# An announced closing branch at the head of the attention loops of four engines

## The chip, the cores and the metric

The kernel runs on one core of a Trainium2 chip. The metric is device time in microseconds (us) of one execution. Before the change the median of three runs is 5063.49 us (5063.31 to 5064.97).

## What is computed

One layer of a language model over 16 sequences of 256 tokens with 256 features, in float32: an embedding lookup, an attention layer, and a mixture of eight experts. The attention is a delta rule with a state S of 128 x 128 for each sequence and each of 8 heads. Cut to what matters:

```python
q = l2norm(silu(conv(x @ Wq))); k, v = likewise, 3 of each a token
def step(S, inp):                     # over the 256 tokens
    S = S * exp(gt)
    for i in range(3):
        kS = einsum('bhd,bhde->bhe', ki, S)
        S = S + bi * (ki * (vi - kS))
    return S, einsum('bhd,bhde->bhe', qt, S)
o = rmsnorm(o) * silu(x @ Wg)
h = h + o @ Wo
```

The experts follow: each token goes to the best of 8 experts with a capacity, through two matrices with a GELU between them.

## The kernel before, in words

The kernel is written engine by engine: in every stage each engine has its own program, and semaphores alone order them. Four stages stand one behind the other with a barrier between them: `embed` (lookup, layer norm, transposes, gates), `attention`, `project_and_route`, and `experts` with `combine`. Nothing outside `attention` is touched.

`attention` cuts the 256 tokens into 8 chunks of 32 (that is 96 rows of keys, 3 a token). An item is one head with one chunk, for all 16 sequences at once; there are 64 items, head by head. For an item TensorE projects 7 tiles (keys, query, values) out of the normed input (L567), ScalarE evicts each one twice out of PSUM (`raw` at L724 and, times the last tap of the convolution, `cv` at L725), VectorE adds the other three taps (L838), and ScalarE applies the SiLU (L749). The grams of the keys (L580) go to VectorE, which builds the triangular system `up` (L853 to L883). The system's inverse is put together from blocks of 12 in three levels (L627 to L656); the blocks themselves are inverted on VectorE after a trip through DRAM. Then come the products with the state (L663), the solve (L674), the output (L683), the update of the state (L689 on TensorE, L1009 on VectorE) and the mean square of the output (L693), by which ScalarE (L816) and VectorE (L845, L847) scale it. GpSimd gates the output (L1039), SyncE stores it.

The items overlap: while item `it` is solved, the grams and the system of item it + 1 and the projections of item it + 2 are made. The order of the projections and transposes among the rest is written out by hand (`PRE` and `SLOTS`, the "stream"): each goes through one of two PSUM banks of `pj`, so TensorE can be two such steps ahead of ScalarE's evictions and no more.

The loops: TensorE, ScalarE, VectorE and GpSimd each run the helper `pairs` (L459), a hardware loop of 32 passes over a body with two items written out (u = 0 and u = 1), so the back edge comes after every second item. Its counter, its closing compare-and-branch and the first steps of its registers stand in the profile under line 461. SyncE has a loop of its own over the 8 heads. What the four engines do first in a pass:

- TensorE (body from L595) waits for the last SiLU and for the state, and makes 16 grams, four for each of four PSUM banks: on `wa_`, `wb_` and the two halves of `tb`. Each takes two matmuls, so 8 matmuls stand on `wa_`, 8 on `wb_` and 16 on `tb`. Then it goes into the stream, whose first step is a projection (4 matmuls of L567).
- VectorE starts with `halo` (L825), which carries the last three columns of `raw` over to the next chunk, and goes on with the system.
- ScalarE waits for the first projection and evicts it (L724).
- GpSimd makes a mask for the decay (L1020).

At the end of a pass TensorE's last step is L693, VectorE's the last part of the state (L1009), ScalarE's the square root of L816.

The waits at the head of TensorE's body:

```python
pe.wait_ge(S["silu"], (it + 2) * TT)
pe.wait_ge(S["state"], it * 4 + 2)
for g in grams(it + 1, 1 - u):
    if g == 2:
        pe.wait_ge(S["rt"], it + 1)
    elif g < 2:
        pe.wait_ge(S["state"], it * 4 + 3 + g)
stream(PRE)
```

Of the kernel before, what the change touches and what calls it, by code (L numbers as in the profile page):

```python
# [25 lines left out]
IT = H * NC_  # L26
# [365 lines left out]
def attention(nc, t, head, ident, o_dram, sem):  # L392

    with ExitStack() as ctx:
# [63 lines left out]

        def pairs(eng, body):  # L459

            with eng.Fori(0, IT // 2) as i:
                for u in range(2):
                    body(i * 2 + u, u)

# [85 lines left out]
        def _(pe):  # L550
# [43 lines left out]
            def body(it, u):  # L594
# [98 lines left out]
                pe.matmul(rms_ps, t["one_d"][:, :], osq[:, :], start=True, stop=True).then_inc(S["rms"], 1)  # L693

            pairs(pe, body)

        @block.scalar
        def _(act):
# [64 lines left out]
            def body(it, u):  # L763
# [52 lines left out]
                act.activation(rt[:, :], rms_ps, ACT.Sqrt, bias=t["eps_rms"][:, :]).then_inc(S["rt"], 1)  # L816

            pairs(act, body)

        @block.vector  # L820
        def _(dve):
# [143 lines left out]
            def body(it, u):  # L965
# [39 lines left out]
                for g in range(4):  # L1005
# [6 lines left out]
                    ins.then_inc(S["state"], 1)  # L1012

            pairs(dve, body)
            scale_outputs(IT)

# [570 lines left out]
```

## Time and profile before

| | |
|---|---|
| median of three runs | 5063.49 us |
| the profiled execution | 5063.5 us |
| its span, first to last instruction | 5061.8 us |
| TensorE (PE) busy | 4486.2 us, 89% |
| VectorE (DVE) busy | 3277.1 us, 65% |
| ScalarE (ACT) busy | 2726.9 us, 54% |
| GpSimd (POOL) busy | 880.5 us, 17% |
| mean granted clock of TensorE | 0.896 |

Busy time counts the instructions that work on data. Register steps, branches and semaphores are run by an engine's sequencer, which can be ahead of its engine; they aren't counted as busy, and in the rows below their engine carries a q (PEldq, DVEq). TensorE stands there twice, as PE for the matmuls and PEld for the loads of their weights. An idle time that the profile puts down to "issue" is one in which the engine waited for no semaphore that the profile shows: its sequencer had not yet handed it the instruction. The granted clock is 1.0 at 2.4 GHz and 0.5 at 1.2 GHz.

### The profile page before, as it was taken

The page shows a single profiled execution, that of the slowest core. Times are in us where ns is not written, and L with a number is a line of the kernel's source. Part 1 is how long each engine was busy: PE and PEld are TensorE (multiplying, and loading weights), DVE is VectorE, ACT ScalarE, POOL GpSimd, SP SyncE. Part 2 cuts the span into 40 slices and gives each one's busy share as a digit, 9 for nine tenths or more (in the row PEclk, how much of TensorE's full clock was granted, in tenths as well). Part 3 has the DMA queues.
Part 4 walks back from the last instruction along what each step waited for, and adds up shares of the span by engine and source line. Part 5 has one row for each costly group of instructions (what it writes and reads, how often), then busy time and mean ns, then how long its engine had stood idle before and what let it go on. Part 6 is the DMA issues. An engine that isn't in the chain of part 4 may idle for free. (4 is left out here: it accounts for less than half of the span.)

```text
span 5061.8 us, 90250 instructions
## 1 busy us (share of the span) xinstructions
PE 4486.2 (89%) x31444; PEld 3554.8 (70%) x31444; DVE 3277.1 (65%) x7389; ACT 2726.9 (54%) x5407; POOL 880.5 (17%) x713
## 2 busy tenths in 40 slices
PE   2799999999999999999999999999999999987994
PEld 1577777777777777777777777777777777775773
DVE  5777777766677767677666777777766677643111
ACT  2655555565566555555656655555665665532220
POOL 3111111111111111111111111111111111112002
PEclk8899888899899989888998998988988889888997
DMA  3000100000001000010001000100000000043222
GB/s 128 7 12 12 19 12 12 12 18 12 12 12 19 14 12 11 12 20 12 10 12 20 13 12 11 18 13 12 11 17 13 12 12 18 12 150 116 91 84 79
DMA packets 496407, 140.03 MB, mean 28 GB/s; under 512 B 419873, under 2 KB 480801, under 8 KB 495361
## 3 DMA queue, kind: packets, MB, share of 16 engines
q1 hardware_dynamic: 484992, 114.09, 11.0%
q0 software_dynamic: 4608, 12.59, 0.8%
q8 instruction: 328, 5.37, 0.4%
q10 hardware_dynamic: 6272, 6.29, 0.4%
q14 instruction: 207, 1.69, 0.1%
HBM read 76.17 MB, written 56.32 MB: 26 GB/s over the span
## 5 line engine op out<-in xcount | busy, mean ns | idle before, releaser
L567 PE MATMUL pj<-xnT,w_h 128*128 (+1 forms) x1848 | 961.2, 646 | 229.4 <-ACT cv L725 224.3
L838 DVE SCALAR_TENSOR_TENSOR cv<-raw,cw,cv 128x512 f32<-128x512 f32 x1386 | 1133.5, 822 | 34.0 <-ACT cv L725 1.4
L724 ACT COPY raw<-pj 128x512 f32<-128x512 f32 x462 | 273.1, 591 | 867.2 <-PE pj L567 820.2
L567 PEld LDWEIGHTS pj<-xnT,w_h 128*128 128x128 f32 x1848 | 329.7, 198 | 532.1 <-ACT cv L725 276.7
L999 DVE SCALAR_TENSOR_TENSOR xs<-tb,sm,xs 96x128 f32<-96x128 f32 x512 | 138.8, 339 | 481.3 <-PE tb L663 480.9
L1027 POOL TENSOR_TENSOR edx<-edx,qmask 96x512 f32<-96x512 f32 x66 | 82.8, 1254 | 1571.4 <-ACT sdn L718 1571.4
L733 ACT ACTIVATE kd<-pj,sm 96x128 f32<-96x128 f32 x1024 | 287.3, 364 | 87.7 <-PE pj L571 87.7
L1039 POOL TENSOR_TENSOR og<-rt,gate 128x512 f32<-128x512 f32 x65 | 105.2, 1618 | 1260.2 <-DVE rt L847 1260.2
L725 ACT ACTIVATE cv<-pj,cw 128x512 f32<-128x512 f32 x462 | 317.0, 686 | 0.0
L737 ACT ACTIVATE xs<-pj,sm 96x128 f32<-96x128 f32 x1024 | 287.1, 366 | 0.0
L567 PE MATMUL pj<-xnT,w_g 128*128 x256 | 214.0, 984 | 81.1 <-ACT sdn L718 81.1
L683 PE MATMUL ta<-up,xs 128*128 128x32 f32 x2048 | 245.0, 280 | 0.0
L683 PEld LDWEIGHTS ta<-up,xs 128*128 128x128 f32 x2048 | 244.2, 199 | 0.0
L571 PEld LDWEIGHTS pj<-ident,vq 128*96 128x96 f32 x1024 | 120.8, 126 | 140.2 <-issue 140.2
L845 DVE RECIPROCAL rt<-rt 128x512 f32<-128x512 f32 x65 | 217.2, 3342 | 0.3 <-ACT rt L816 0.3
L663 PEld LDWEIGHTS tb<-state,kq 128*128 128x128 f32 x1024 | 174.5, 256 | 56.6 <-issue 56.6
L571 PEld LDWEIGHTS pj<-ident,kq 128*96 128x96 f32 x1024 | 123.6, 134 | 122.5 <-issue 122.2
L1073 POOL TENSOR_TENSOR osq<-osq,qsq 128x512 f32<-128x512 f32 x64 | 81.8, 1278 | 701.6 <-ACT osq L810 701.6
L980 DVE TENSOR_TENSOR p<-wa_,lmask 48x384 f32<-48x384 f32 (+1 forms) x128 | 70.0, 547 | 195.4 <-PE wa_ L627 195.4
L749 ACT ACTIVATE kq<-cv 128x512 f32<-128x512 f32 x264 | 193.9, 816 | 2.6 <-DVE cv L838 2.6
L627 PE MATMUL wb_<-zt,up 96*96 96x48 f32 x2048 | 194.9, 248 | 0.0
L627 PE MATMUL wa_<-zt,up 96*96 96x48 f32 x2048 | 189.8, 246 | 0.0
(275 smaller groups left out, 9842.9 us busy)
## 6 DMA issues: line engine op xcount, KB each, us to landing
o_dram<-og SPq DMA_DIRECT2D x64, 256.0 KB, 3.5
o_in<-o_dram SPq DMA_DIRECT2D x64, 256.0 KB, 4.9
zd_dram<-zl SPq DMA_DIRECT2D x65, 144.0 KB, 2.2
ud_dram<-up SPq DMA_DIRECT2D x520, 9.0 KB
zt<-zd_dram SPq DMA_DIRECT2D x520, 9.0 KB
w1s<-in_L_ffn_w SPq DMA_DIRECT2D x8, 1024.0 KB, 6.4
w2s<-in_L_ffn_w SPq DMA_DIRECT2D x8, 1024.0 KB, 9.8
w_h<-in_w_heads SPq DMA_DIRECT2D x9, 896.0 KB, 4.9
```

What stands on the lines that cost most here:

```text
L567: mm = pe.matmul(bank, w, src, start=(h2 == 0), stop=(h2 == KD_ - 1))
L571: mm = pe.transpose(bank[0:R, j * HD:(j + 1) * HD], src[:, 4 * a + j, :], ident[:, :])
L627: mm = pe.matmul(GW[g][0:R if lev > 0 else R // 2, j * R // 2:(j + 1) * R // 2], lhs, lo_hi(zt, lev, 0)[:, b], start=True, stop=True)
L663: mm = pe.matmul(KSB[g][:, j * HD:(j + 1) * HD], kq[:, u, b, :], state[:, b, :], start=True, stop=True)
L683: mm = pe.matmul(o_ps[:, b * C:(b + 1) * C], xs[:, b, :], up[:, u, b, R:], start=True, stop=True)
L724: act.copy(raw[:, tile, :, CS - 1:], bank)
L725: ins = act.mul(cv[:, tile, :, :], bank, cw[:, tile, CS - 1:CS])
L733: ins = act.mul(kd[:, b, :], bank[0:R, j * HD:(j + 1) * HD], sm[:, u, 3, b:b + 1])
L737: ins = act.mul(xs[0:R, b, :], bank[0:R, j * HD:(j + 1) * HD], sm[:, u, 4, b:b + 1])
L749: act.activation(dst, cv[:, tile, :, :], ACT.Silu).then_inc(S["silu"], 1)
L838: dve.scalar_tensor_tensor(out=cv[:, tile, :, :], in0=raw[:, tile, :, i:i + C], scalar=cw[:, tile, i:i + 1], in1=cv[:, tile, :, :], op0=AL ...
L845: dve.reciprocal(rt[:, :], rt[:, :]).then_inc(S["rr"], 1)
```

## The change

The helper `pairs` builds its loop through the program's general loop call, for the one engine that calls it, and asks there for `hint_back_edge`. The loop then has one instruction more at the head of its body, ahead of everything else: a branch hint that names the loop's closing compare-and-branch and where that goes. The number of passes, the bodies and the semaphores stay as they are. SyncE's loop doesn't go through `pairs` and isn't changed.

```diff
         def pairs(eng, body):
 
-            with eng.Fori(0, IT // 2) as i:
+            with nc.Fori(0, IT // 2, engines=[eng.engine], hint_back_edge=True) as i:
                 for u in range(2):
                     body(i * 2 + u, u)
```

## Rows read from the trace of the kernel before

**Rows 1.** The page's first line: the span.
```profile
span 5061.8 us, 90250 instructions
```

**Rows 2.** Windows, one item each: length, busy (count) by engine, PEclk, DMA share, GB/s.
```profile
4380.50:4445.10 64.60, 61.22 (x455) 49.27 (x454) 46.91 (x109) 38.26 (x79) 10.69 (x8) 0.89 0.09 14
...
318.08:386.71 68.63, 61.73 (x455) 48.62 (x454) 46.85 (x109) 40.84 (x81) 11.71 (x9) 0.90 0.08 11
...
2981.08:3048.74 67.66, 61.67 (x455) 49.74 (x454) 47.15 (x110) 40.79 (x81) 11.71 (x9) 0.90 0.08 12
...
1249.66:1318.66 69.00, 63.24 (x455) 49.86 (x454) 46.84 (x108) 40.81 (x81) 11.71 (x9) 0.88 0.08 12
```

**Rows 3.** Timeline of TensorE in mid-pass: start, length, engine, line, operation.
```profile
1052.16 1.02 PE L693 MATMUL tb<-osq,one_d 128*128 128x512 f32 x2
1053.02 1.03 PE L580 MATMUL wa_<-kq 128*96 128x128 f32 x8
...
1056.51 1.88 PE L567 MATMUL pj<-xnT,w_h 128*128 x4
```

**Rows 4.** Timeline of TensorE across a back edge; brackets: idle time ahead of it.
```profile
983.59 1.02 PE L693 MATMUL tb<-osq,one_d 128*128 128x512 f32 x2
984.89 1.11 PE L580 MATMUL wa_<-kq 128*96 128x128 f32 x8 [0.27 <-issue]
...
987.86 1.55 PE L580 MATMUL tb<-kq 128*96 128x128 f32 x12 [0.55 <-issue]
989.25 1.88 PE L567 MATMUL pj<-xnT,w_h 128*128 x4
```

**Rows 5.** Waits: who waited for what, us in total, times, longest.
```profile
DVE raw L825 <- issue: 61.1, 31, 2.2
...
PE tb L580 <- issue: 16.6, 31, 0.9
```

**Rows 6.** The loops' branches (L461), whole span: ns min/median/max, first and last start.
```profile
L461 PEldq COMPARE_BRANCH  x32: 83/3500/3902, 315.0 to 4442.3; - x32
...
L461 DVEq COMPARE_BRANCH  x32: 55/63/69, 317.9 to 4445.0; - x32
...
L461 ACTq COMPARE_BRANCH  x32: 40/45/55, 318.8 to 4445.8; - x32
```

**Rows 7.** The same line, 980 to 989 us: branches and each body's first register step.
```profile
L461 PEldq COMPARE_BRANCH  x1: 3340/3340/3340, 981.3 to 981.3; - x1
...
L461 DVEq COMPARE_BRANCH  x1: 63/63/63, 983.9 to 983.9; - x1
...
L461 PEldq FUSED_REGOPS  x1: 59/59/59, 984.7 to 984.7; - x1
...
L461 DVEq FUSED_REGOPS  x1: 74/74/74, 986.7 to 986.7; - x1
```

**Rows 8.** Timeline of TensorE across the first and the last of 31 taken back edges.
```profile
317.64 1.02 PE L693 MATMUL tb<-osq,one_d 128*128 128x512 f32 x2
...
323.10 1.45 PE L567 MATMUL pj<-xnT,w_h 128*128 x3
...
4311.29 1.02 PE L693 MATMUL tb<-osq,one_d 128*128 128x512 f32 x2
...
4316.50 1.88 PE L567 MATMUL pj<-xnT,w_h 128*128 x4
```

**Rows 9.** ScalarE at the head of a body (timeline), and its table loads (by line).
```profile
991.35 1.28 ACT L724 ACT_TABLE_LOAD   x1 [6.01 <-PE pj L567]
...
L724 ACT ACT_TABLE_LOAD  x32: 1283/1283/1283, 193.2 to 4318.6; - x32
...
L753 ACT ACT_TABLE_LOAD  x33: 1283/1283/1283, 152.9 to 4325.4; - x33
```

**Rows 10.** Timeline of VectorE behind the end of its loop.
```profile
4446.45 3.35 DVE L845 RECIPROCAL rt<-rt 128x512 f32<-128x512 f32 x1 [0.32 <-ACT rt L816]
```

**Rows 11.** DMA queues, 990 to 1110 us: packets, MB, share of 16 engines.
```profile
q8 instruction: 8, 0.13, 0.4%
```

## The prediction

> **What bounds the kernel now.** I read the trace in the order whole, one pass of the loop, the seam between two passes. The span is 5061.8 us [rows 1]; the profiled execution took 5063.5, the median of the three runs is 5063.49, so the sum below is made against 5063.5 and needs no correction. The attention loop fills 4.2 ms of it: 32 passes of two items each. I cut the stretch from the first to the last rms matmul of L693 (the last matmuls of an item) into 63 halves, one for each item. They come in two kinds. An item in the middle of a pass takes 64.60 us, with TensorE busy for 61.2 of them: TensorE bounds it. An item that begins behind a taken back edge takes 67.66 to 69.00 [rows 2]. Over all halves the means are 64.70 (32 of them) and 68.43 (31), so the seam and what follows from it costs 3.73 us a pass. That difference is what the change can touch, and the next question is how much of it is the branch.
>
> Laid side by side from L693 to the first projection matmul of L567, the two kinds differ in two places. In mid-pass the row goes through in 1056.51 - 1052.16 = 4.35 us [rows 3]. Behind the back edge near 984 us it takes 989.25 - 983.59 = 5.66 [rows 4]: the gram matmuls of L580 start 0.44 late (1.30 us behind L693 instead of 0.86), and after 20 of them the array stops again: the last 12 of the 16 on tb stand apart, behind 0.55 us of idle time. What is left of the 1.31, 0.87, goes with this second stop, its slow restart included. It is put down to "issue", 31 times, once for each taken back edge [rows 5]. VectorE has the same: its first instruction of the body, L825, waits on nothing but "issue" 31 times, 61.1 us or 1.97 each [rows 5].
>
> The sequencers say why. TensorE's compare-and-branch lasts 3500 ns by the median, and 83 ns the one time it is not taken; ScalarE's, whose loop body is short, lasts 45 [rows 6]. Near 984, TensorE branches at 981.3 and takes up the next instruction at 984.7; VectorE branches at 983.9 and goes on at 986.7 [rows 7]. Both wait for code: the head of their body is no longer at hand when they jump to it.
>
> **The change part by part.** Four engines (not SyncE) get one instruction at the head of the body, which announces the closing branch. No work, tile or semaphore moves.
>
> TensorE, the part that pays. If the head's code is there when the branch comes, the 3.4 us of [rows 7] shrink to about the 83 ns of [rows 6]. The array doesn't gain 3.4, since the sequencer runs ahead of it: it had reached the branch at 981.3, while the array was busy to 984.6 (L693 [rows 4]). What the array gains is the first stop. The second goes too by my reading: the stretch of code behind the head is asked for only after the head runs; that would then be 3.3 us earlier, while the array gets to this point 0.44 earlier at most. The row L693 to L567 then takes the 4.35 of mid-pass. Near 984 that is 5.66 - 4.35 = 1.31; at the first back edge 323.10 - 317.64 - 4.35 = 1.11, at the last 4316.50 - 4311.29 - 4.35 = 0.86 [rows 8]. Over all 31 the mean is 1.306 (0.77 to 2.02). So 31 x 1.306 = 40.5 us.
>
> Is it on the path? Yes: what follows at the head is a chain in which ScalarE waits for TensorE's first projection (6.01 us idle before L724 [rows 9]) and TensorE then for ScalarE's eviction. ScalarE has nothing else to be late with, and VectorE, which would be late next, is itself let go 1.97 us earlier [rows 5]. That VectorE gain has no price of its own, but without it VectorE would eat part of TensorE's.
>
> What stays in these halves: a table load of 1283 ns at L724 and one at L753, 32 and 33 in all, so one of each for a pass [rows 9]. The first stands wholly on the chain just named. The announcement doesn't touch them, so the halves don't come down to 64.7.
>
> The announcing instruction. No row shows it. Its nearest kin are the sequencer's own register steps at 59 and 74 ns [rows 7]; between nothing and 32 x 74 ns = 2.4 us. I take nothing: TensorE's sequencer is 3.3 us ahead of the array there, ScalarE sits idle for 6.01 us right behind it [rows 9]. Without that cover it costs the 2.4 on the engine that bounds.
>
> The exit. The last branch isn't taken, and what was announced is then the wrong place. TensorE's 83 ns could become 3.5 us, unseen: 4442.3 and 3.5 end at 4445.8, ahead of L845 below, which the rest of the stage waits for. VectorE's last branch at 4445.0 plus the 2.8 us of [rows 7] gives 4447.8, where L845 now starts at 4446.45 [rows 6, 10]; L845 heads the chain to the last store, so this costs 1.4 us once (bounds: 0 and 2.8).
>
> Sum: 5063.5 - 40.5 + 1.4 = **5024.4**.
>
> A rule against row: the rows put 3500 ns on TensorE's branch and 45 on ScalarE's. The Trainium skill, page "Advanced Engine Details and Errata", section "Control Flow Timing", gives a compare-and-branch about 108 ns whatever the engine; as an estimate by that page 31 branches hold 3.3 us in all, and the result would be 5060, no change that can be told. The measured 3500 ns decides against it.
>
> **The rivals.**
>
> More comes back. Of the 3.73 us, the stops are 1.31 and the table load at L724 1.28; the remaining 1.14 is L753's load and the granted clock. The same instructions took 67.66 in one half and 69.00 in another, at a mean granted clock of 0.90 and 0.88 [rows 2], with stretches at 1.2 instead of 2.4 GHz. If an array that no longer stops at the head is granted the clock of the shortest half every time, another 68.43 - 67.66 = 0.77 us a pass comes: 5024.4 - 24 = 5001. Against: stretches at 1.2 GHz occur in mid-pass halves too (0.89 there), and 64.60 hardly moves. By the other sign, halves like the longest would give 5024.4 + 31 x 0.57 = 5042; I keep both within the range.
>
> Half of it. Only the jump is prepared, and the code behind the head is still late for the array: the second stop (0.87 near 984) stays, the gain is 31 x 0.44 = 13.6, and 5063.5 - 13.6 + 1.4 = 5051. For: nothing in the trace shows when the second stretch of code would be asked for. Against: the 3.3 us of lead.
>
> Nothing. The announcement stands at the very head, a whole pass (some 133 us) ahead of its branch. If it is acted on there and then, the head is at hand anyway, and by the branch it has gone as now: 5063.5 plus up to 2.4, so 5064.
>
> Slower. The announced head is held for the whole pass, and takes the room in which the next stretch of code is made ready now. Queue q8, which I take for that of TensorE (its body is by far the longest), fetches 8 pieces of code between 990 and 1110 us of one pass [rows 11], none of which stops the array now. If each did, as the one behind the head does (0.87), the pass would gain 0.44 at the branch and lose 8 x 0.87 = 6.96: 5063.5 + 31 x 6.5 = 5265. It decides from the first such stop a pass on, as one costs twice what the first stop gives back. For: code is fetched all through a pass, so the body doesn't stay and room is short. Against: an engine that takes in 8 pieces without one stop of its array has some lead to lose. The Trainium skill, page "Runtime: NRT & Kernel Launch", section "Instruction fetch mechanics", says that the instruction memory is only two lines and that a taken branch out of this window stalls for a fetch; by that rule a held head would leave a single line, which is this rival. The stall agrees with TensorE's 3500 ns, the number of lines is not in any row here.
>
> **How the numbers follow.** Both stops gone 0.58 (5024), more comes back 0.18 (5001), half of it 0.08 (5051), nothing 0.09 (5064), slower 0.07 (5265). A measurement of this kernel can tell about 0.2%, 10 us, from no change. The first three lie more than that below 5063.5: faster 0.84; same 0.09; slower 0.07. The range goes from 4995, a little under the second case (the clock could give a little more than the shortest half showed), to 5051, the third; outside lie the last two cases and the tail of the clock, together just under 0.2. The exit's and the announcement's bounds move it by 2 us and lie inside.
>
> **What would show it.** Right: in the profile after, TensorE's compare-and-branch of L461 falls from 3500 to some 100 ns, the "issue" wait before L825 and that before L580 on tb are gone, the 16 matmuls on tb stand in one piece behind the back edge, L693 to L567 takes 4.35 there too, and the halves behind a back edge last about 67.1 us. Both table loads are still there. Wrong: branches that still last 3 us (nothing); a first stop gone with the second in place (half); new "issue" waits in the middle of the body (slower); or all stops gone and halves still at 68.4, which would mean that ScalarE or VectorE held the chain all along.

## The result, and the profile after

The changed kernel takes 5072.69 us (median of 20 runs, 5068.0 to 5075.1), the kernel before beside it 5064.51 (20 runs, 5063.06 to 5066.74). The ratio is 1.0016, 95% interval 1.001 to 1.0022: no gain, and a loss at the edge of what I said can be told from no change (0.2%). The two profiled spans differ by 9.1 us [rows 1]:

```profile
span 5070.9 us, 90378 instructions
```

The announcement does what it says. Line L461 again (ns min/median/max, first and last start):

```profile
L461 PEldq BRANCH_PREFETCH_HINT  x32: 36/36/45, 172.1 to 4309.6; - x32
...
L461 DVEq BRANCH_PREFETCH_HINT  x32: 39/39/56, 187.5 to 4312.1; - x32
...
L461 PEldq COMPARE_BRANCH  x32: 87/370/411, 315.2 to 4443.1; - x32
```

TensorE's branch falls from 3500 ns [rows 6] to 370, the hint itself costs 36. Both waits of [rows 5] are gone. TensorE's timeline across the back edge near 984 us (start, length, line, operation; brackets: idle ahead and releaser):

```profile
983.83 1.02 PE L693 MATMUL tb<-osq,one_d 128*128 128x512 f32 x2
...
986.43 1.91 PE L580 MATMUL tb<-kq 128*96 128x128 f32 x16
988.18 1.88 PE L567 MATMUL pj<-xnT,w_h 128*128 x4
989.90 0.60 PE L571 MATMUL pj<-ident,vq 128*96 128x128 f32 x4
992.81 3.68 PE L567 MATMUL pj<-xnT,w_h 128*128 x4 [2.31 <-ACT cv L725]
```

The 16 matmuls on tb are one piece, and L693 to L567 takes 988.18 - 983.83 = 4.35 us, the mid-pass value [rows 3], where it took 5.66 [rows 4]. The next line is the answer to where the time went: the second projection, the same four matmuls, lasts 3.68 us. In the kernel before, behind the same 2.31 us of waiting for the same eviction, it lasted 1.98 (its TensorE timeline):

```profile
993.88 1.98 PE L567 MATMUL pj<-xnT,w_h 128*128 x4 [2.31 <-ACT cv L725]
```

That is the granted clock. Windows of the changed kernel (columns as in [rows 2], PEclk third from the end): two halves behind a back edge, one in mid-pass, and the stretch of that projection.

```profile
984.26:1052.16 67.90, 62.88 (x455) 50.25 (x454) 47.21 (x109) 40.86 (x81) 11.71 (x9) 0.87 0.08 11
1116.89:1185.63 68.74, 62.88 (x456) 49.20 (x454) 47.01 (x109) 40.87 (x81) 11.71 (x9) 0.88 0.08 11
1052.16:1116.89 64.73, 60.08 (x455) 48.55 (x454) 47.01 (x109) 38.29 (x79) 11.69 (x9) 0.92 0.13 26
...
992.80:996.50 3.70, 3.69 (x6) 1.48 (x7) 3.70 (x13) 0.97 (x4) 0.00 (x0) 0.54 0.02 4
```

and the kernel before in its stretch of that projection:

```profile
993.80:996.50 2.70, 2.42 (x8) 1.15 (x8) 2.70 (x12) 1.64 (x7) 0.00 (x0) 1.00 0.03 9
```

A granted clock of 0.54 is nearly all at 1.2 GHz, 1.00 is 2.4. It is no accident of one pass. The second projection behind a back edge lasts over 2.5 us in 3 of 31 passes before and in 31 of 31 after (mean 2.14 and 3.42). Counted from the second matmul of L693, the means over the 31 are: first projection 5.23 us before and 3.92 after, third projection 13.26 and 13.24. What the head gives is lost again within ten microseconds. The halves behind a back edge last 68.30 by the mean (68.43 before), those in mid-pass 64.83 (64.70), and the loop from the first to the last L693 is 4192.04 us long (4191.74). The clock records of the trace add up to 925 us at 1.2 GHz in the loop, against 836 before. An array at half speed for 89 us more loses some 44 us, as an estimate that takes it as busy throughout, and 40.5 were gained.

Of the 9.1 us, 8.5 stand behind the loop: the router stage (from the load of wo_s to that of xe) takes 188.36 us instead of 185.23, the expert stage (to the combine) 367.84 instead of 362.47. Among the waits of the changed kernel that the kernel before doesn't have there are these three (us in total, times, longest):

```profile
ACT hT L1470 <- issue: 30.0, 1, 30.0
...
PEld hp L1440 <- ACT hT L1470: 4.2, 1, 4.2
...
DVE st L1326 <- issue: 1.7, 1, 1.7
```

In the router stage VectorE stops for 1.69 us ahead of L1326. TensorE, which waits for VectorE's xc, then runs at the lower clock once more, as its timeline shows, first after and then before the change:

```profile
4515.30 1.82 PE L1248 MATMUL tp<-ident,xc 128*128 128x128 f32 x8 [2.17 <-DVE xc L1334]
4516.92 2.88 PE L1225 MATMUL pr<-wo_s,o_in 128*128 128x256 f32 x8
```
```profile
4513.28 1.09 PE L1248 MATMUL tp<-ident,xc 128*128 128x128 f32 x8 [0.51 <-DVE xc L1334]
4514.20 1.89 PE L1225 MATMUL pr<-wo_s,o_in 128*128 128x256 f32 x8
```

TensorE is idle for 1.66 us more, and (1.82 - 1.09) + (2.88 - 1.89) = 1.72 us slower: together that is a little over the stage's 3.1. In the expert stage a DMA issue on ScalarE's sequencer holds up the activation behind it; ScalarE's timeline after and before:

```profile
4703.03 4.96 ACTq L1474 DMA_DIRECT2D ye_dram<-ye  x1
4708.13 2.00 ACT L1470 ACTIVATE hT<-hp,b1s 128x384 f32<-128x384 f32 x4 [30.04 <-issue]
```
```profile
4697.21 0.47 ACTq L1474 DMA_DIRECT2D ye_dram<-ye  x1
4697.90 0.58 ACT L1470 ACTIVATE hT<-hp,b1s 128x384 f32<-128x384 f32 x1 [23.31 <-PE hp L1440]
```

Counted from the stage's start (4645.00 and 4641.38), that activation comes at 63.1 instead of 56.5 us.

### The profile page after: what moved, and what is told of

The parts are those of the page before. It is cut to its first block and busy times, and to the rows that moved or that the text cites. A ratio compares the mean times of both kernels' runs of the same rounds, so it can differ in the third digit from the quotient of the medians.

```text
span 5070.9 us, 90378 instructions
## 1 busy us (share of the span) xinstructions
PE 4519.7 (89%) x31444; PEld 3571.7 (70%) x31444; DVE 3280.5 (65%) x7389; ACT 2730.5 (54%) x5407; POOL 881.9 (17%) x713
## 5 line engine op out<-in xcount | busy, mean ns | idle before, releaser
L567 PE MATMUL pj<-xnT,w_h 128*128 (+1 forms) x1848 | 1004.6, 671 | 222.7 <-ACT cv L725 217.6
L724 ACT COPY raw<-pj 128x512 f32<-128x512 f32 x462 | 273.6, 592 | 908.5 <-PE pj L567 842.5
L567 PEld LDWEIGHTS pj<-xnT,w_h 128*128 128x128 f32 x1848 | 338.6, 203 | 540.1 <-ACT cv L725 272.2
L567 PE MATMUL pj<-xnT,w_g 128*128 x256 | 212.2, 976 | 84.9 <-ACT sdn L718 84.9
L845 DVE RECIPROCAL rt<-rt 128x512 f32<-128x512 f32 x65 | 217.2, 3341 | 0.3 <-ACT rt L816 0.3
```

Of the source, the lines that this page charges most:

```text
L567: mm = pe.matmul(bank, w, src, start=(h2 == 0), stop=(h2 == KD_ - 1))
L724: act.copy(raw[:, tile, :, CS - 1:], bank)
L845: dve.reciprocal(rt[:, :], rt[:, :]).then_inc(S["rr"], 1)
```

## The experiments

My theory after the two traces was that the clock takes the gain, because the array does the head faster and then stands, waiting for ScalarE's evictions. Rivals: that VectorE or ScalarE holds the chain, that the announcement of one engine harms another, and, behind the loop, that only the shift of the code by an instruction matters. Loops are measured from the first to the last L693; "the edge" is the back edge. The kernel before ran beside each group: 5064.8, 5065.13, 5064.74 and 5065.27 us.

**One engine alone.** TensorE (pe_only), VectorE (dve_only), ScalarE (act_only), and GpSimd (pool_only):

```diff
-            with nc.Fori(0, IT // 2, engines=[eng.engine], hint_back_edge=True) as i:
+            with nc.Fori(0, IT // 2, engines=[eng.engine],
+                         hint_back_edge=eng.engine in (mybir.EngineType.PE,)) as i:
```

> The announcement on TensorE alone. Theory (clock): TensorE's stops at the head are gone as with all four, L693 to the first L567 takes 4.35 us behind a back edge, and the second projection of L567 runs at 1.2 GHz and takes 3.7 us instead of 2.0, so the halves behind a back edge stay at 68.2 to 68.5 us and the loop is worth less than 10 us either way. Rival (another engine takes the gain): VectorE, which still waits 1.97 us for its code, now holds the chain, and the second projection comes late at full clock. Behind the loop: if TensorE's own announcement does the damage there, its first closing branch in the expert loop lasts 3.2 us again and part of the 8.6 us stays; VectorE's wait before L1326 (1.7 us) and ScalarE's before L1470 (30 us, some 7 of them new) should be gone.

> The announcement on VectorE alone. Both theories: TensorE's branch lasts 3.5 us as before, its two stops are there, L825 no longer waits (0 instead of 61.1 us), and nothing in the loop comes of it: halves of 68.4 and 64.7 us, loop within 5 us of before. Behind the loop: if VectorE's own announcement costs something there, its wait before L1326 (1.7 us) is back and the stage of the router is about 2 us longer, and the rest of the 8.6 us is gone.

> The announcement on ScalarE alone, whose body needed no code fetched before. Both theories: nothing changes in the loop (within 5 us). Behind the loop: if ScalarE's own announcement is what makes it wait in the expert loop, the wait of L1470 on issue (30 us, once) is there and the kernel is 4 to 7 us slower than before; if it isn't, the kernel is within 2 us of before.

> GpSimd alone announces its branch. The 5.4 us that the expert stage became longer with all four announcements (362.47 to 367.84) came with none of TensorE's (362.36), VectorE's (362.43) and ScalarE's (364.20) alone, but for 1.7 us. If GpSimd's brings the rest, the expert stage is near 366 us here, the loop and the router stage stay (4191.7 and 185.2), and the total is near 5068. If it takes several announcements together, all stages are as before and the total is 5064 to 5066.

The loops and stages are those of each kernel's profiled execution, in us.

| announces | us (10 runs each) | ratio, interval | loop | router | experts |
|---|---|---|---|---|---|
| none (profile of before) | | | 4191.74 | 185.23 | 362.47 |
| TensorE | 5064.69 | 1.0, 0.999 to 1.0009 | 4191.31 | 185.39 | 362.36 |
| VectorE | 5067.42 | 1.0005, 0.9996 to 1.0015 | 4191.34 | 188.79 | 362.43 |
| ScalarE | 5065.82 | 1.0002, 0.9992 to 1.0012 | 4190.79 | 185.35 | 364.20 |
| GpSimd | 5063.68 | 1.0, 0.999 to 1.001 | 4191.84 | 185.11 | 362.36 |

TensorE's announcement alone takes away both of its stops (first projection at 3.92 in all passes), gains nothing, and has the second projection at 1.2 GHz in 31 of 31 passes. Its TensorE timeline:

```profile
988.54 1.88 PE L568 MATMUL pj<-xnT,w_h 128*128 x4
990.25 0.60 PE L572 MATMUL pj<-ident,vq 128*96 128x128 f32 x4
993.17 3.40 PE L568 MATMUL pj<-xnT,w_h 128*128 x4 [2.31 <-ACT cv L726]
```

So what takes the gain back is not another engine's announcement, nor VectorE's late head: the second projection starts 1.31 us earlier, as with all four, and only its own length grows. VectorE's alone makes the router stage 3.6 us longer, and GpSimd's does nothing. I had expected 4 to 7 us from ScalarE's alone if the wait at L1470 were its doing; it brings 1.7.

**Filling the wait.** If the clock takes the gain, work for the array in the idle stretch should release it. Nine matmuls of the identity with itself, into a part of PSUM that nobody reads before it is written again: with all four announcements (warm), with none (warm_before), with TensorE's alone (pe_warm).

```diff
-                stream(PRE)
+                stream(PRE[0:2])
+                if u == 0:
+                    for j in range(9):
+                        pe.matmul(ta[:, 1, 0:P], ident[:, :], ident[:, :], start=True, stop=True)
+                stream(PRE[2:])
```

> The change on all four engines, and in the first item of each pass 9 matmuls of the identity by itself into a part of PSUM that nobody reads, put between the first pair of steps of the stream and the second, where the array sat idle for 2.3 us before the slow projection. Theory (clock): the array isn't idle ahead of the second projection, which then runs at full clock (2.0 us instead of 3.7); the halves behind a back edge come down by 1.3 to 1.7 us to about 66.7, the loop by 40 to 50 us, and the kernel to about 5025. Rival (the pass is held elsewhere): the second projection may run at full clock, but the time shows up again further down in the half, which stays at 68.3; kernel 5068 to 5076. Second rival (the fill itself is in the way): the second projection starts later than 8.55 us behind L693.

> The kernel before (no announcement, TensorE's two stops in place) with the same 9 idle matmuls between the first and the second pair of the stream. Theory (the change's gain of 1.3 us a pass is real and the clock takes it back): the second projection ran at full clock here already in most passes, so the fill has little to give, the row from L693 to it stays at 13.2 us, and the kernel stays some 30 to 45 us above its like with the announcement (about 5035 to 5065 against 4999). Rival (the fill alone makes the gain, the announcement has no part in it): the kernel comes down as far as with the announcement, to within 10 us.

> The announcement on TensorE alone, with the 9 idle matmuls. Theory: the loop is as short as with all four announcing (4137 us from the first L693 to the last, against 4192), and behind the loop the stages are as long as before (the router 185.3, the experts 362.4 us), so the kernel lies 8 us under the one with all four: about 5000, the fastest so far. Rival (VectorE's announcement is needed once the array no longer loses the time): the loop is 10 us longer or more, and VectorE's wait before L825 stands on the path.

| filled | us | ratio, interval | loop | halves behind the edge | us at 1.2 GHz |
|---|---|---|---|---|---|
| all announce | 5008.36 (4 runs) | 0.9881, 0.986 to 0.9902 | 4137.46 | 66.25 | 799 |
| none | 5056.45 (10) | 0.9984, 0.9975 to 0.9994 | 4188.64 | 68.28 | 809 |
| TensorE | 4972.13 (4) | 0.9813, 0.9796 to 0.9829 | 4102.56 | 65.47 | 628 |

The last three columns are of the profiled executions, which took 5018.76, 5062.44 and 4977.24 us; the four of warm took 4996 to 4999 twice and 5018 to 5019 twice. The fill without an announcement is worth 0.16%, the announcement without the fill nothing, both together up to 1.87%. Between none and all four announcing, both filled, the us at 1.2 GHz are nearly the same (809 and 799); the first projection comes 1.40 us earlier, which over 31 passes is 43 of the 51 us between the two loops. So the head's gain is real once the second projection keeps its 1.98 us. TensorE's timeline of pe_warm shows the filled gap and the projection behind it at full speed:

```profile
974.44 0.60 PE L572 MATMUL pj<-ident,vq 128*96 128x128 f32 x4
974.87 2.17 PE L619 MATMUL ta<-ident 128*128 128x128 f32 x18
977.35 1.98 PE L568 MATMUL pj<-xnT,w_h 128*128 x4 [0.30 <-ACT cv L730]
```

This is the version that beats both kernels, by more than I had expected (about 5000 us). Its halves behind the edge are 2.96 us shorter than those of the kernel before. 1.46 of that is there at the first product of the inverse, which starts 18.18 us behind the start of L693 instead of 19.64: the head's gain, kept. The other 1.50 comes later in the half, which now has 8.48 us at 1.2 GHz instead of 13.76. I hadn't planned that half of the gain, and no run shows why it comes: it is luck. VectorE's announcement isn't needed here. In warm the halves behind the edge alternate between 64.7 and 67.9, so that it has the later gain in every other one only; why all four announcing are worse than TensorE alone inside the loop stays open.

**Shortening the wait instead (pe_table).** With TensorE's announcement, a square root nobody needs brings ScalarE's table back early, so that the table load at L724 [rows 9] leaves the chain.

```diff
+                if u == 0:
+                    act.activation(spare[:, :], t["eps_rms"][:, :], ACT.Sqrt)
```

> The announcement on TensorE alone, no fill; ScalarE takes a square root of one column at the head of each pass, so that its table is loaded while it has nothing to do, instead of at L724 with TensorE waiting. Theory: both table loads (at L724 and at L753) are gone from the chain, the array is idle for 1.0 instead of 2.3 us ahead of the second projection, which starts at 7.3 us behind L693 as in mid-pass; if the shorter idle time keeps the clock up, the halves behind a back edge come to about 65 us and the kernel to about 4965; if the clock drops all the same, to about 5010. Rival (table loads cost nothing, the chain is elsewhere): 5060 to 5065.

Measured 5098.25 us (4 runs), ratio 1.007, 1.0053 to 1.0087: slower, and my expectation missed. The head itself became that of mid-pass: the wait ahead of the second projection fell from 2.31 to 1.03 us and the projection ran in 1.98. But a new stop came behind it. The first product of the inverse now starts 16.56 us behind the start of L693, as in mid-pass, and the next one needs `p`, which VectorE makes; VectorE does not announce here and still waits for its code at the head (rows of the waits, then TensorE's timeline):

```profile
DVE raw L829 <- issue: 61.5, 31, 2.3
...
PE wa_ L648 <- DVE p L984: 56.2, 32, 2.0
```
```profile
1010.03 2.02 PE L648 MATMUL wa_<-p,yc 48*96 48x48 f32 x16 [1.76 <-DVE p L984]
1011.85 2.76 PE L648 MATMUL wb_<-p,yc 48*96 48x48 f32 x16
```

TensorE stands there for 1.69 to 2.02 us behind each of the 31 back edges, 0.17 by the mean in pe_warm and not at all in the changed kernel. So here VectorE holds the chain, and the clock falls behind this stop. The low stretch was not abolished, it moved. Windows of one half from L693 on, in pieces of 20 us, in the changed kernel and in pe_table:

```profile
984.26:1004.26 20.00, 15.68 (x78) 9.20 (x77) 18.66 (x39) 10.81 (x24) 4.29 (x3) 0.91 0.07 11
1004.26:1024.26 20.00, 20.00 (x192) 16.65 (x190) 12.70 (x20) 11.25 (x31) 0.49 (x1) 1.00 0.09 12
1024.26:1044.26 20.00, 19.30 (x155) 16.73 (x153) 12.40 (x38) 15.00 (x23) 4.66 (x4) 0.83 0.11 14
```
```profile
988.16:1008.16 20.00, 17.31 (x106) 10.81 (x104) 17.27 (x39) 11.32 (x29) 2.28 (x2) 1.00 0.01 2
1008.16:1028.16 20.00, 18.24 (x140) 14.98 (x139) 12.11 (x19) 7.90 (x21) 2.51 (x2) 0.83 0.16 21
```

In pe_table the clock falls in the second piece (0.83 against 1.00), in the products of the inverse; the halves come to 69.35 us. The same edit with VectorE announcing too wasn't run.

**More filling (pe_warm_more).** pe_warm still stood for 0.8 to 1.2 us ahead of the later projections at the head of a half. So the fill went to all of them, in both halves.

```diff
+                stream(PRE[0:2])
+                fill(9 if u == 0 else 13)
+                stream(PRE[2:4])
+                fill(10)
+                stream(PRE[4:6])
+                fill(10)
+                stream(PRE[6:])
```

> TensorE alone announces its branch; the array gets matmuls that nobody reads ahead of each of the three later pairs of projections, in both halves of a pass (9, 10 and 10 in the half behind the back edge, 13, 10 and 10 in the other). With filling at one place alone the loop had 628 us at 1.2 GHz left, and the array still stood for 0.83 to 1.17 us ahead of each later pair. If those stretches at 1.2 GHz follow the idle time ahead of the pairs, the granted clock of the loop rises, the halves behind the back edge all come to 65 us and the loop falls by 5 to 25 us below the 4102.6 us of the kernel filled at one place: 4950 to 4968 us in all. If the rest of the low stretches has another place, or more work brings the clock down as the earlier table load did, it stays at 4972 or goes above 4980.

5177.03 us (4 runs), ratio 1.0224, 1.0207 to 1.0241: the slowest of all. Windows of a half behind the edge in pe_warm, then in pe_warm_more:

```profile
968.80:988.80 20.00, 17.70 (x118) 12.18 (x117) 17.29 (x39) 12.10 (x28) 2.31 (x2) 1.00 0.01 2
988.80:1008.80 20.00, 19.89 (x185) 16.76 (x184) 15.07 (x29) 10.93 (x27) 2.48 (x2) 1.00 0.16 22
1008.80:1028.80 20.00, 18.04 (x151) 16.39 (x150) 11.02 (x30) 15.81 (x24) 5.73 (x5) 0.93 0.11 14
```
```profile
1010.54:1030.54 20.00, 19.70 (x131) 14.98 (x130) 17.45 (x39) 10.69 (x24) 2.32 (x2) 1.00 0.01 3
1030.54:1050.54 20.00, 20.00 (x194) 16.65 (x192) 13.61 (x21) 11.24 (x31) 2.47 (x2) 1.00 0.15 21
1050.54:1070.54 20.00, 19.30 (x142) 16.22 (x140) 11.04 (x36) 13.73 (x23) 4.66 (x4) 0.74 0.11 14
```

The first 40 us are at full clock in both. In the third piece the fuller kernel falls to 0.74, though its array was busy for 19.30 of the 20 us. But the clock is the smaller part of the loss: the fill is longer than the waits that it fills. TensorE's timeline in mid-pass, ahead of the second projection, in pe_warm, where it stands for 1.04 us, and in pe_warm_more, where the fill takes 3.07:

```profile
1039.32 0.60 PE L572 MATMUL pj<-ident,vq 128*96 128x128 f32 x4
1040.96 1.98 PE L568 MATMUL pj<-xnT,w_h 128*128 x4 [1.04 <-ACT cv L730]
```
```profile
1084.35 0.60 PE L572 MATMUL pj<-ident,vq 128*96 128x128 f32 x4
1084.79 3.07 PE L597 MATMUL ta<-ident 128*128 128x128 f32 x26
1087.69 1.88 PE L568 MATMUL pj<-xnT,w_h 128*128 x4
```

The first product of the inverse comes 20.44 us behind the start of L693 instead of 16.56 in mid-pass, and 20.12 instead of 18.18 behind a back edge, all at full clock. By the means that is 32 x 3.88 + 31 x 1.94 = 184 of the 198 us by which the loop is longer than that of pe_warm. The halves last 68.1 to 68.5 us, the mid-pass ones too, though these have hardly more time at 1.2 GHz (12.48 us a half instead of 11.41). In pe_warm the nine matmuls took 2.17 us of a wait of 2.31 and the second projection started no later. So this run does not show whether a fill that fits the later waits would help.

**Behind the loop.** Does the code's place matter, or the announcement? shift has no announcement, but one instruction more at the head of VectorE's and ScalarE's bodies. no_pool announces on all but GpSimd, pe_act on TensorE and ScalarE (the edit is that of the first diff with other engines).

```diff
             with eng.Fori(0, IT // 2) as i:
+                if eng.engine in (mybir.EngineType.DVE, mybir.EngineType.Activation):
+                    eng.sem_inc(S["mark"], 1)
```

> The kernel before with one neutral instruction (a semaphore that nobody waits for) at the head of the loop bodies of VectorE and ScalarE, so that the code behind it is shifted by one place as by the announcement. Nothing is announced. If what costs 3.2 us in the router's stage (a wait of VectorE before the line of the sum, 1.5 us) and some us in the experts' is the shift of the code, both are here too, and the kernel is 3 to 9 us slower than before. If it is what the announcement leaves behind at the loop's end, the stages last 185.3 and 362.4 us as before. The loop itself: within 5 us of before by either.

> TensorE, VectorE and ScalarE announce their branches, GpSimd does not. The router stage is longer by 3.3 to 3.6 us (188.5), as VectorE's alone made it. If GpSimd's announcement carries the rest of the expert stage's 5.4 us, that stage is 362.5 to 364.2 here and the total near 5068; if the other engines together do it, the expert stage is near 367.8 and the total near 5072.

> TensorE and ScalarE announce their branches, VectorE and GpSimd do not. The router stage is as before (185.2 to 185.6), since VectorE's announcement alone lengthened it. If TensorE's and ScalarE's together make the expert stage longer, as the two fetches that fall together there with all four suggest (TensorE's first branch back 3193 ns, ScalarE's wait of 30 us at L1470), it is near 367.8 us and the total near 5069 to 5070. If VectorE's is needed for it, by the shift of 3.3 us that it brings, the expert stage is at 362.4 to 364.2 and the total 5064 to 5066. The loop is that of TensorE's alone: 4191 to 4192 us, halves behind the back edge of 68.3 to 68.5.

| | us (10 runs each) | ratio, interval | router | experts |
|---|---|---|---|---|
| shift | 5064.8 | 0.9999, 0.999 to 1.0009 | 185.54 | 362.02 |
| TensorE, VectorE, ScalarE | 5072.45 | 1.0015, 1.0005 to 1.0025 | 188.47 | 368.05 |
| TensorE, ScalarE | 5070.53 | 1.0011, 1.0001 to 1.002 | 185.37 | 367.90 |

A shift of VectorE's and ScalarE's code by one instruction costs nothing; TensorE's was not shifted. The router stage's 3.1 to 3.6 us come whenever VectorE announces, and only then. The expert stage's 5.4 us come when TensorE and ScalarE both announce; ScalarE alone brings 1.7, TensorE alone none. ScalarE's timeline of pe_act has the same held issue as the changed kernel:

```profile
4701.93 4.68 ACTq L1475 DMA_DIRECT2D ye_dram<-ye  x1
4706.75 1.99 ACT L1471 ACTIVATE hT<-hp,b1s 128x384 f32<-128x384 f32 x4 [30.09 <-issue]
```

3.1 and 5.4 make 8.5 of the 9.1 us. A stretched issue alone isn't the cost, and ScalarE's announcement isn't needed for one: in pe_table, where TensorE alone announces and ScalarE's body has a square root more, the same issue lasts 3.50 us, and the expert stage 362.82. So a part of the code's place in the expert stage isn't excluded. Why an announcement whose loop has ended leaves code late in a later stage stays open.

## Why the prediction was wrong

- **The stops go.** Right in size and place: 31 first projections come 1.31 us earlier (5.23 to 3.92), the forecast was 1.306, and both stops go together, so "half of it" fell. The branch itself came down to 370 ns and not to some 100, unseen by the array. "Nothing" fell as a mechanism, though its time, 5064, is the nearest of all, by luck: the announcement works and is paid back.
- **"Is it on the path? Yes"** is the step that failed. The chain from TensorE's first projection to ScalarE and back is there, and neither VectorE nor ScalarE took the gain (pe_only); VectorE, which I had named as the next to be late, held the array in pe_table (1.69 to 2.02 us a pass) and hardly anywhere else. I followed the chain in microseconds of the kernel before, and left the next link, the second projection, without a price of its own, that is at the 1.98 us that it had had. It has two prices, 1.98 and 3.1 to 3.7. Taking out the stops moved it from the one to the other in 28 of 31 passes, 1.28 us by the mean, and filling the wait ahead of it (pe_warm) or shortening it (pe_table) moved it back. Why the clock had stayed up behind the two stops is open. Of some 48 us between forecast and result, 40.5 are this step and 8.5 the stages behind the loop, less the 1.4 that I had given the exit.
- **The clock's bound.** I had the clock as a spread round the gain, from 0.77 us a pass more to 0.57 less, by the shortest and longest halves [rows 2]. It took the whole 1.31, since the low stretch came in every pass and not in a mix of them. That the same instructions took 67.66 and 69.00 us was the warning, and I read it as a spread about the mean and not as a price that the change itself could set. The prediction's own sign for wrong, stops gone and halves still at 68.4, came true (68.30), but its reading of it, that ScalarE or VectorE held the chain, did not.
- **The exit.** Forecast 1.4 us at L845 (0 to 2.8). L845 begins 1.35 us behind the last L693 before and after, so nothing was lost there. Behind it 8.5 us were, in stages that the change doesn't touch, which I hadn't thought of as part of the exit.
- **The hint's own cost** of nothing holds: 31 to 39 ns by the median, hidden. Both table loads are still there, 32 and 33 times.
- **"Slower" by a held line** fell: no new "issue" wait of the array in the body, and q8, which I took for TensorE's, fetches fewer pieces of code (299, 328 before).
- **The rule weighed against the row.** The Trainium skill, page "Advanced Engine Details and Errata", section "Control Flow Timing", gives a compare-and-branch about 108 ns. TensorE's 3500 ns before and 370 after both stand above it, and the measurement decides. That 5060, the estimate by it, lies nearer to the result than my sum is luck.

On the clock itself: in pe_warm an array that worked through the gap kept 2.4 GHz. The Trainium skill, page "TensorE: Matmul & The Clock Gate", section "What's actually happening", says that the slow clock is the default and that activity releases the throttle. The second projection of pe_warm (1.98 us where it was 3.40 in pe_only) agrees with it; the third piece of pe_warm_more (19.30 of 20 us busy, 0.74) does not, and there the measurement decides. No run shows what sets the clock in that piece.

## What to carry to other kernels

A stall at the head of a loop that TensorE bounds is worth its length only if the granted clock behind it stays: before pricing a removed stop, look whether the stretch behind it has run at both levels, and take the slow one as a bound. Where the shorter head leaves the array waiting, fill that one gap, try it alone, and keep the fill shorter than the wait: in pe_warm 2.17 us in a wait of 2.31 started nothing later, in pe_warm_more 3.07 us in one of 1.04 did. Announce a branch only on the engine that gains from it, look after each step which engine is the next to be waited for (VectorE in pe_table), and compare the stages behind the loop as well.

## What the runs showed of the hardware that was not expected

- The announcement brings TensorE's taken branch from 3500 to 370 ns and takes away a second stop of 0.87 us behind it.
- After the loop has ended, VectorE's announcement costs 1.5 to 1.7 us of stopped issue in the next stage, doubled by TensorE's clock to 3.1 to 3.6. With TensorE's and ScalarE's together one DMA issue on ScalarE lasts 4.7 to 5.1 us instead of 0.47, and its stage 5.4 us longer.
- An idle time of 2.31 us ahead of a projection came with 2.4 GHz behind it in 28 of 31 passes of one kernel and with 1.2 GHz in 31 of 31 of another; the idle time alone doesn't decide.
- A busy array doesn't always keep its clock: in pe_warm_more it was busy for 19.30 of 20 us at a granted clock of 0.74. The longer halves of that kernel (64.78 to 68.36 us in mid-pass) are mostly the fill's own time, not the clock's.
